# A second fill paced by block tiles, weight parts behind the first token loads, and an expert pass begun inside the second route

## The edit

The 8 fills of half 1 no longer stand in one batch in front of the group loads. Six are issued one by one, each when ScalarE has copied out two further tiles of blocks (x_out counts two a tile); the last two, and weight part 1, come behind xin 0 to 3; weight parts 2 and 3 come together behind xin 4 and 5. On TensorE and VectorE the two opening steps of expert pass 0 (turn 0 and 1, first product of group 0; staging of keys for groups 0 and 1) are moved into route 1, between the running counts and the owners. ScalarE's order is unchanged.

```diff
--- before.py
+++ after.py
@@ -64,7 +64,8 @@
     BUILT = 4
     LAST = ROUTES - 1
     PARTS = 4
-    AHEAD = 1
+    FILL_STEP = 2
+    FILL_AMONG = 6
     EP = E // PARTS
     UNROLLED = [5 * UN, UN, 5 * UN, UN]
     PLACED_BEFORE = [2, 0, 4, 6]
@@ -412,20 +413,21 @@
                 load_x(c)
             sp.wait_ge(zero_ready, 1)
             rows = P * zero.shape[1] // D
-            for h in range(HALVES):
-
-                for k in range(SLOTS[h] // rows):
-                    sp.dma_start(Xs[h][k * rows:(k + 1) * rows, :].rearrange("(p a) d -> p (a d)", p=P),
-                                 zero[:, :]).then_inc(filled[h], 16)
-                    if h == 0 and k == 1:
-                        load_weights()
-                if h == 0:
-                    for c in range(RC, NT // CH):
-                        load_x(c)
-                    load_experts(sp, 0)
-                else:
-                    for i in range(AHEAD, HALVES):
-                        load_experts(sp, i)
+
+            def fill(h, k):
+                sp.dma_start(Xs[h][k * rows:(k + 1) * rows, :].rearrange("(p a) d -> p (a d)", p=P),
+                             zero[:, :]).then_inc(filled[h], 16)
+
+            for k in range(SLOTS[0] // rows):
+                fill(0, k)
+                if k == 1:
+                    load_weights()
+            for c in range(RC, NT // CH):
+                load_x(c)
+            load_experts(sp, 0)
+            for k in range(FILL_AMONG):
+                sp.wait_ge(x_out, 2 * (FILL_STEP * k + 2))
+                fill(1, k)
 
             def scatter_done(r):
 
@@ -462,14 +464,17 @@
                     for g in range(UN):
                         load(g, n0 + g, g % UN)
                 if r == 0:
-                    load_experts(sp, HALVES)
+                    load_experts(sp, 1)
+                    for k in range(FILL_AMONG, SLOTS[1] // rows):
+                        fill(1, k)
                 if r >= HALVES:
 
                     sp.wait_ge(combined, HT * (r - HALVES + 1))
                 for g in range(UN, UN + 2):
                     load(g, n0 + g, g % UN)
                 if r == 0:
-                    load_experts(sp, HALVES + 1)
+                    for i in range(HALVES, PARTS):
+                        load_experts(sp, i)
                 turns = (ng - UN - 2) // UN
                 with sp.Fori(0, turns) as i:
                     for u in range(UN):
@@ -656,6 +661,8 @@
                 for j in range(2):
                     nc.tensor.matmul(bank45[:, j, :], ones_b[:, :], runs[:, j * eh:(j + 1) * eh, :].rearrange("p e t -> p (e t)"),
                                      start=False, stop=False)
+                if r == 1:
+                    experts(0, rest=False)
                 pe.wait_ge(start_ready, r)
                 nc.tensor.matmul(bank67[0:1, 1, 0:NG * SG], ones_b[0:E, 0:1], past[:, 0:NG * SG],
                                  start=True, stop=True).then_inc(owner_mm, 1)
@@ -985,7 +992,7 @@
 
             route_blocks()
             route(1)
-            experts(0)
+            experts(0, begin=False)
             experts(1)
             attend(0)
             route(2)
@@ -1389,6 +1396,8 @@
                 nc.vector.tensor_scalar(start_d[:, :], ident[0:E, 0:E], start_c[:, 0:1], None, ALU.mult).then_inc(start_ready, 1)
                 if r == HALVES:
                     shifts(ATT_BASE[1], 0)
+                elif r == 1:
+                    experts(0, rest=False)
 
                 dve.wait_ge(owner_mm, r)
                 nc.vector.tensor_scalar(owner[0:1, h, 0:NG * SG], bank67[0:1, 1, 0:NG * SG], float(E - 1), None, ALU.min).then_inc(owner_ready, 1)
```

## What the kernel has to compute

```python
def ffn(x):                                # x is the layernorm of the tokens
    xf = x.reshape(-1, 128)                # 4096 tokens
    sel = sigmoid(xf @ expert_sel.T)       # 64 experts
    sel_val, sel_idx = top_k(sel, 4)       # 4 experts for each token
    gates = zeros((4096, 64)).at[arange(4096)[:, None], sel_idx].set(sel_val)
    h = einsum('nd,kde->nke', xf, keys)    # keys (64, 128, 128)
    return einsum('nke,kev->nv', relu(h) * gates[:, :, None], values)   # values (64, 128, 128)

x = x + 0.5 * ffn(layernorm(x))
x = x + attention(layernorm(x))            # causal, one head of 128
x = x + 0.5 * ffn(layernorm(x))
```

## Where the time went without the edit

| what | value |
|---|---|
| time, median of 3 (lowest, highest) | 669.1 us (663.93, 670.5) |
| the profiled execution: time, span | 665.45 us, 663.7 us |
| TensorE matmul, weight load | 86%, 77% of the span busy |
| VectorE, ScalarE, GpSimd | 58%, 55%, 64% |
| DMA engines, 0 to 10, 10 to 70, 80 to 90 us | 0.79, 0.95 to 1.02, 0.37 busy |
| GpSimd, block scatters | 32, the first at 35.29 us, most of them 0.94 us with 0.30 us between |
| GpSimd, gathers of pass 0 | first at 192.47 us |

### Profiler output for the unedited kernel

The page is one execution under the profiler, slowest core; times in us unless marked ns, Lnnn a source line. Parts: engine busy times, 40 slices in busy tenths (PEclk is TensorE's granted clock), DMA queues, the critical chain, the costliest instruction groups (busy, mean ns, idle before and its releaser), DMA issues.

```text
span 663.7 us, 15657 instructions
## 1 busy us (share of the span) xinstructions
PE 568.6 (86%) x4257; PEld 509.4 (77%) x4258; DVE 387.1 (58%) x1843; ACT 364.5 (55%) x744; POOL 425.2 (64%) x462
## 2 busy tenths in 40 slices
PE   2699857999989998479885599978999999999797
PEld 2599837999989998256663367667998989999696
DVE  7777472338723644556668845676457453655672
ACT  5275314766767766555562556554755557776400
POOL 3066457777337777777763777774777735777772
PEclk9999659999999999698995899977989999999989
DMA  8999869988779886222211111116977657999794
GB/s 318 394 405 356 301 215 357 282 278 261 234 242 288 280 263 215 66 54 52 53 48 29 45 52 53 52 53 192 286 238 227 209 174 232 283 280 268 200 346 182
DMA packets 86715, 138.67 MB, mean 209 GB/s; under 512 B 12289, under 2 KB 48129, under 8 KB 83457
## 3 DMA queue, kind: packets, MB, share of 16 engines
q1 hardware_dynamic: 70320, 98.85, 44.8%
q0 software_dynamic: 15616, 38.04, 18.5%
q10 hardware_dynamic: 720, 1.08, 0.4%
HBM read 65.31 MB, written 72.61 MB: 208 GB/s over the span
## 4 chain that ended last, share of the span: by engine, by line
PE 57%; POOL 12%; DVE 10%; issue 9%; DMA 6%; ACT 4%; DVEq 0%; ACTq 0%; SPq 0%; POOLq 0%
PE bank L793 14%; PE bank L804 13%; POOL yg L576 12%; PE bank L780 7%; PE bank L881 4%; PE bank L935 3%; PE bank L958 3%; PE bank L748 3%; DMA sorted_in<-yg,work 2%; DMA sorted_out<-yout 2%; DVE res L1679 2%; PE bank L948 2%; PE bank L627 2%; DVE stats L1293 1%; PE bank L615 1%
## 5 line engine op out<-in xcount | busy, mean ns | idle before, releaser
L576 POOL DMA_INDIRECT yg<-sorted_out,pos x192 | 183.1, 954 | 92.1 <-issue 92.1
L559 POOL DMA_INDIRECT sorted_in<-xln,pos x192 | 188.8, 984 | 80.0 <-issue 57.3
L1704 DVE COPY wk<-keys_sb 128x128 f32 x528 | 91.2, 253 | 112.9 <-PE bank L793 96.8
L793 PE MATMUL bank<-sxT,wk 128*128 128x128 f32 x1056 | 144.5, 281 | 8.0 <-ACT sxT L1150 3.9
L804 PE MATMUL bank<-vals_sb,hT 128*128 x1056 | 141.4, 278 | 0.0
L793 PEld LDWEIGHTS bank<-sxT,wk 128*128 128x128 f32 x1056 | 131.7, 196 | 11.5 <-issue 6.2
L804 PEld LDWEIGHTS bank<-vals_sb,hT 128*128 128x128 f32 x1056 | 130.2, 194 | 0.6
L1164 ACT COPY yout<-bank 128x512 f32<-128x512 f32 x132 | 77.4, 586 | 55.6 <-PE bank L804 35.5
L1156 ACT ACTIVATE hT<-bank 128x512 f32<-128x512 f32 x132 | 79.0, 599 | 40.1 <-PE bank L793 39.2
L1150 ACT COPY sxT<-bank 128x512 f32<-128x512 f32 x132 | 77.8, 590 | 34.9 <-PE bank L780 33.3
L780 PE MATMUL bank<-ident,xin 128*128 128x128 f32 x528 | 83.0, 282 | 8.5 <-DMA xin<-sorted_in 6.6
(11 more groups left out here) (220 smaller groups left out, 749.4 us busy)
## 6 DMA issues: line engine op xcount, KB each, us to landing
xin<-sorted_in SPq DMA_DIRECT2D x132, 256.0 KB
sorted_out<-yout SPq DMA_DIRECT2D x128, 256.0 KB
sorted_in<-work SPq DMA_DIRECT2D x17, 1024.0 KB, 14.7
keys_sb<-in_L_ffn_keys_dram SPq DMA_DIRECT2D x4, 1024.0 KB, 13.4
vals_sb<-in_L_ffn_values_dram SPq DMA_DIRECT2D x4, 1024.0 KB, 13.5
sorted_in<-xln,pos POOLq DMA_INDIRECT x192, 2.2
yg<-sorted_out,pos POOLq DMA_INDIRECT x192
res<-in_L_attn_x_dram SPq DMA_DIRECT2D x8, 256.0 KB, 9.1
```

What stands on the lines that cost most here:

```text
L559: nc.gpsimd.indirect_dma_start(out=Xs[h], out_offset=bass.IndirectOffsetOnAxis(ap=pos[:, t, k:k + 1], axis=0), in_=xln[:, t, :], in_offset ...
L576: nc.gpsimd.indirect_dma_start(out=yg[:, m % YR, k, :], out_offset=None, in_=Ys[h], in_offset=bass.IndirectOffsetOnAxis(ap=pos[:, h * HT + ...
L793: last = nc.tensor.matmul(bank23[:, s, q * P:(q + 1) * P], wk[:, u, q, :], sxT[:, s, q * P:(q + 1) * P], start=True, stop=True)
L1704: last = nc.vector.tensor_copy(wk[:, s, q, :], keys_sb[:, bass.ds(e, 1), :].rearrange("p o d -> p (o d)"))
```

## Timing with the edit

Run time went up by 0.96%.

The changed kernel takes 675.52 us, the kernel before 669.26 us (medians of 17 runs each); the ratio is 1.0096 with a 95% interval of 1.007 to 1.0121. It is slower by 1%. The prediction was 666 us, with a range of 658 to 672, and "within 1%" as the likeliest case. The profiled executions took 673.45 and 665.45 us, with spans of 671.7 and 663.7 us; each trace is one execution, so the two differ by 8.0 us where the medians differ by 6.3.

A forecast was written before the change was run, and what follows sets the result against it. Block tiles queued behind fills, then the first expert pass waiting for its first store, were taken as bounds. 11 us gained at the front mostly return as store wait, leaving about 2 us, perhaps 1 more: 666 us, range 658 to 672.

The forecast's parts named there:

- within 1%: Whole kernel: the changed time lies within 1% of the kernel before; chance 0.65.
- the first store's landing sets the pass: First expert pass: whatever moves its first store's landing, 111.3 us before, moves the pass and GpSimd's gathers behind it.
- 28 us from the first token load to the store: From 81 us about 11 MB pass at 387 GB/s, 28 us; first store lands near 109.5 instead of 111.3.
- the 32 block scatters could be issued by about 76 instead of 87, and the first token load land near 81: First half's block tiles: with 4.2 MB gone from ahead, first token load lands near 81 instead of 92.3, 11 us.
- the DMA engines' idle time is mostly moved into the paced tiles: DMA engines before the first store: about 8 us of idle time is mostly moved into the paced tiles, not removed.
- 11 us gained against 9.5 us given back: First token load to first store: 11 us gained at the front return as longer store wait; about 2 us left.
- path to the slower side: Ahead of the first store: TensorE's half clock and an emptier queue make it land at 114, kernel 674 us.
- a queue left emptier than counted: DMA queue: paced fills leave it emptier than counted; part of the slower case, store at 114, kernel 674 us.
- TensorE restarting at half clock after its idle time: Before the first store: TensorE, idle 10 us and more, restarts at half clock; part of the 674 us case.
- the opening steps bring nothing by themselves: First expert pass started inside the route: first products near 87 instead of 96 us, no separate time gain counted.

## Looking back

### Why the prediction was wrong

**The main cause.** The change moved 4.2 MB (a weight part of 2.1 MB and two fills) from ahead of the block tiles to between the first token loads and the first store of expert pass 0. There the DMA engines are full (1.03 busy, 412 GB/s from 100.2 to 112.5 us) and TensorE waits for them. The first token load came 2.5 us sooner, the first store landed 7.4 us later (118.69 instead of 111.29 us), and the end followed: 675.52 us instead of 669.26. With just those 4.2 MB put back ahead of the tiles, and everything else of the change kept, the store landed at 110.08 us and the kernel took 666.47 us, ratio 0.9964 (0.9933 to 0.9995) to the kernel before. With 6.3 MB more moved the same way, all eight fills, it took 692.3 us (one run).

The traces of all eight kernels show the dose. The bytes are the mean rate of the DMA engines in the stretch times its length; the moments are those of one execution each, the time is the median.

| kernel | first token load landed, us | first store landed, us | between them, us | moved between them, MB | time, us |
|---|---|---|---|---|---|
| before | 92.14 | 111.29 | 19.2 | 7.1 | 669.26 |
| before, with the opening steps in the route | 92.3 | 110.44 | 18.1 | 6.7 | 667.75 |
| changed, 4.2 MB put back ahead of the tiles | 90.14 | 110.08 | 19.9 | 6.8 | 666.47 |
| changed, one weight part put back ahead | 92.01 | 115.41 | 23.4 | 9.0 | 669.36 |
| changed, one weight part issued after the store | 89.08 | 112.22 | 23.1 | 8.6 | 673.88 |
| changed | 89.65 | 118.69 | 29.0 | 11.2 | 675.52 |
| changed, opening steps behind the route | 87.27 | 116.67 | 29.4 | 11.1 | 675.88 |
| changed, all eight fills behind the token loads | 89.31 | 133.0 | 43.7 | 17.2 | 692.3 |

**Right: the first store's landing sets the pass.** The prediction said that whatever moves this landing moves the pass and GpSimd's gathers behind it. From the landing to the first gather it took 81.2 us before and 82.1 in the changed kernel, and 81.0 to 82.2 in four of the runs. It took 83.7 with one weight part put back ahead of the tiles, and 85.1 with one issued after the first store, where a later store waited 9.26 us beside that part. In this last run the time stayed at 673.88 us, the median of eight, with the first store 6.5 us sooner; its trace is of an execution of 668.22 us and does not show why.

**Right: 28 us from the first token load to the store.** The prediction divided about 11 MB by the full queue's 387 GB/s. The trace has 118.69 - 89.65 = 29.0 us, in which the DMA engines moved 11.2 MB at 386 GB/s. The Trainium skill says in "DMA: Bandwidth & Descriptors", section "Queues, rings and completion order", that each DMA engine takes a queue's descriptors in the order of its ring; the trace agrees, as the store waits 14.49 us behind the weight parts that SyncE issued before it, where it had waited 9.43.

**Wrong, the step that failed: "the 32 block scatters could be issued by about 76 instead of 87, and the first token load land near 81", 11 us.** The load landed at 89.65 instead of 92.14: 2.5 us. The prediction took the one wait in the chain that bore the name of a DMA (15.99 us for a block scatter) and the spacing of the scatters (1.25 us) as the only two limits. But 15.99 us is the time from that scatter's issue to its landing, and other places of the ring were worked on meanwhile: ScalarE itself stood 10.5 us for scatters from 30 to 84 us, 3.8 us at the longest. These waits did go; none is left in the kernel after. Their place was taken by waits inside the loop of TensorE, VectorE and ScalarE that makes the tiles. Who waited for whom, us in total, times, longest, before:

```profile
POOL sorted_in L545 <- ACT yg L1141: 40.9, 13, 28.8
ACT yg L1141 <- DMA sorted_in<-yg,work: 10.5, 5, 3.8
DVE work L1515 <- PE bank L739: 8.1, 7, 1.6
ACT yg L1141 <- PE bank L748: 7.5, 9, 2.4
```

and after:

```profile
POOL sorted_in L550 <- ACT yg L1148: 39.0, 11, 28.8
ACT yg L1148 <- PE bank L755: 13.5, 13, 3.3
DVE work L1524 <- PE bank L746: 10.7, 8, 3.3
```

ScalarE's wait for TensorE rose from 7.5 to 13.5 us. The chain of waits of the changed kernel shows what stands in that loop: at every third tile VectorE works on a chunk of the second half's logits between two tiles.

```profile
58.54 0.07 DVE work L1535
58.61 0.34 DVE lg L1309
...
58.98 0.62 DVE top L1317 x4
...
59.83 0.90 DVE left L1324 x5
...
60.82 0.10 DVE mask L1330
...
61.13 0.35 DVE work L1524
```

That is 2.5 us between VectorE's last step for one tile and its first for the next. The last scatter was issued at 84.02 instead of 84.66. With all eight fills taken out from among the tiles and the DMA engines 0.32 busy there, the load still landed at 89.31: taking more transfers away brought no more. With the opening steps put back behind the route it landed at 87.27, though nothing ahead of it differs, so traces differ by 2 us or so: as much as the 2.5 us gained, and far less than the 11 us counted on. That the loop of the engines holds the tiles follows from these waits and from that run; no run shortened the loop, and what each part of it is worth was not separated.

**Wrong for the same reason: that the DMA engines' idle time is mostly moved into the paced tiles.** It grew. In the kernel before they were full from 55 to 72.9 us, and then 0.79 and 0.66 busy up to 83.5 and 100.2 us, which leaves 2.2 + 5.7 = 7.9 us idle. The changed kernel's 0.73, 0.40 and 0.80 in the same stretches leave 4.8 + 6.4 + 3.3 = 14.5 us. The tiles did not speed up enough to use the room that was made, and those 6.6 us of transfers were done in front of the first store instead, which landed 7.4 us later.

**The sum.** The prediction set 11 us gained against 9.5 us given back (81 to 109.5, where it had been 92.3 to 111.3), which left 2 us. With the gain as it was, the first token load at 89.65 plus its own 28 us gives a store at 117.7; it landed at 118.69. The prediction's path to the slower side, 674 us with a store at 114, named two things: a queue left emptier than counted, which is what happened, and TensorE restarting at half clock after its idle time. The second is there too, in the changed kernel:

```profile
110.00:115.00 5.00, 0.20 (x2) 0.01 (x1) 0.26 (x2) 0.00 (x0) 3.83 (x4) 0.94 1.00 410
115.00:120.00 5.00, 1.22 (x5) 0.82 (x5) 0.00 (x0) 1.24 (x3) 3.83 (x4) 0.50 0.97 334
```

(TensorE's busy time is the number behind the 5.00, its granted clock the third from the end.) TensorE was busy 0.20 of 5 us and then had a granted clock of 0.50, its 1.2 GHz level. But it is the small part: the store's 7.4 us make up most of the 8.3 us by which the first gather came later. The ratio of 1.0096 falls just inside the "within 1%" that the prediction held likeliest; that is luck, as a gain of 3 us was forecast and 6.3 us were lost.

**Right: the opening steps bring nothing by themselves.** The prediction gave the opening steps of the pass, moved into the second route, earlier first products, and nothing of the time. With them alone moved, the kernel before took 667.75 us, ratio 0.999 (0.9965 to 1.0016); with them alone put back, the changed kernel took 675.88 us. They do hold the second route up. Waits of VectorE, and then GpSimd's first scatter of the second half, in the changed kernel:

```profile
DVE owner L1403 <- PE bank L667: 8.1, 1, 8.1
104.87 0.98 POOL L564 DMA_INDIRECT sorted_in<-xln,pos  x1 [19.91 <-DMA sorted_in<-work]
```

VectorE waited 8.1 us for the owners, where it had waited 0.6. These scatters started at 104.87 instead of 92.40 us, but they waited for the moved fills, and GpSimd still stood idle for 14.36 us ahead of its first gather, so neither delay reached the end of the pass.

### What to carry to other kernels

A wait that bears a DMA's name in the chain is worth only the distance to the next limit, here 2.5 us of 15.99: before counting what its removal gives, see how long the engine itself stood for it, look for the longest in-order loop of the engines beside it, and give the gain a range down to that. Bytes moved out of one full stretch are paid in the next full one at its rate, here 4.2 MB or 10 us, unless they land in a stretch where the DMA engines idle and nothing waits behind them. With six fills paced among the tiles and the 4.2 MB left ahead of them, the kernel was 0.36% faster than before; the pacing was not run alone.

### What was not expected of the hardware

The issue of a transfer itself took long when SyncE had issued many bytes just before. For the first 1 MB behind the sixth token load (the keys of a weight part) it took 4.20 us in the kernel before, with 2.1 MB of weights issued since the first token loads; 9.51 us in the changed kernel, with 4.2 MB of weights and fills; and 19.12 us with all eight fills behind the token loads, 10.5 MB. The 1 MB issued next (the values of the same part) took 0.43 to 0.47 us. In the timeline of SyncE's issues, before and then after:

```profile
95.08 4.20 SPq L375 DMA_DIRECT2D keys_sb<-in_L_ffn_keys_dram  x1
99.32 0.46 SPq L376 DMA_DIRECT2D vals_sb<-in_L_ffn_values_dram  x1
```

```profile
92.22 9.51 SPq L376 DMA_DIRECT2D keys_sb<-in_L_ffn_keys_dram  x1
101.77 0.43 SPq L377 DMA_DIRECT2D vals_sb<-in_L_ffn_values_dram  x1
```

The long issue stands in the chain of waits, but with 2.1 MB fewer behind it and the issue still 7.92 us long, the first store landed 6.5 us sooner. So here it goes with the bytes that are waiting, and is not the main cause of the loss.
